# The second pair's gating and first combinations moved to the change of phase, and one weight operand rounded sooner

### What does this kernel compute?

```python
W = weights[condition]
y = jnp.einsum('bct,bcd->bdt', x, W)             # x: 128 x 64 x 1024
xf = y.reshape(-1, 1024)                         # 8192 rows
top_vals, top_idx = jax.lax.top_k(xf @ Wr.T, 16)
G = zeros((N, 64)).at[rows, top_idx].set(softmax(top_vals))
h = jnp.einsum('nd,krd->nkr', xf, A)             # 64 experts x rank 16
out = jnp.einsum('nkr,kdr->nd', h * G[:, :, None], B)
return x + out * 2.0
```

### What does the change do?

VectorE's `gate(1)`, `combine(1, S1)` and `combine(1, S2)` move from behind the first pair's fifth addition to directly behind the last combination of pair 0, ahead of `weights_lo(1, 5)`. The wait in `combine(1, S1)` for all seven lo parts of pair 0 becomes a wait for four of them. `add(0, 4)` and `add(0, 5)` go some operations further back. ScalarE's `weights_hi(1, 5)` and `operand_hi(0, 4)` move from behind the first phase's last copy out of PSUM to between its second and third.

```diff
@@ ScalarE, in the loop of the last product of the first phase
+                                elif m == 1:
+                                    weights_hi(1, 5)
+                                    operand_hi(0, 4)
                                 elif m == 3:
                                     gates_out(q)
...
-            weights_hi(1, 5)
-            for j in range(4, PROD):
+            for j in range(5, PROD):
                 operand_hi(0, j)
@@ VectorE, combine
-                        dve.wait_ge(d_lod, PROD * q)
+                        dve.wait_ge(d_lod, PROD * (q - 1) + (4 if q == 1 else PROD))
@@ VectorE, change of phase
-                        if j == 6:
-                            weights_lo(1, 5)
+            gate(1)
+            combine(1, S1)
+            combine(1, S2)
+            weights_lo(1, 5)
             operand_lo(0, 4)
             add(0, 0)
             operand_lo(0, 5)
@@
                 add(0, j)
             weights_lo(1, 6)
-            add(0, 4)
-            gate(1)
-            combine(1, S1)
-            combine(1, S2)
             operand_lo(1, 0)
             operand_lo(1, 1)
-            add(0, 5)
+            add(0, 4)
             operand_lo(1, 2)
             combine(1, S3)
             operand_lo(1, 3)
             combine(1, S4)
             operand_lo(1, 4)
+            add(0, 5)
             operand_lo(1, 5)
             operand_lo(1, 6)
             add(0, 6)
```

### What does the profiler show before the change?

How to read it: one execution, slowest core, us unless ns; L and a number is a source line. 1 busy time by engine, 2 the same in 40 slices (tenths; PEclk the granted TensorE clock), 3 DMA queues, 4 the chain that set the end, 5 groups by cost and what they waited for, 6 DMA issues and landing times.

```text
span 1397.5 us, 25324 instructions
## 1 busy us (share of the span) xinstructions
PE 1378.5 (99%) x10184; PEld 1111.6 (80%) x10184; DVE 855.3 (61%) x1418; ACT 453.1 (32%) x665; POOL 72.2 (5%) x134
## 2 busy tenths in 40 slices
PE   6999999999999999999999999999999999999999
PEld 5787787877877878778778778888888888888887
DVE  4882743635616537355269687666777666777664
ACT  4545334333343253333444422212222212222211
POOL 2200102002002011020000000000000000000000
PEclk9999999999999999999999999999999999999999
DMA  7215424143352153331447766666666666666651
GB/s 264 99 45 180 139 99 143 48 166 106 108 174 84 52 187 110 121 123 63 170 141 267 280 220 233 209 212 225 225 228 220 219 210 225 221 231 228 211 207 61
DMA packets 157683, 236.02 MB, mean 169 GB/s; under 512 B 9982, under 2 KB 120446, under 8 KB 156030
## 3 DMA queue, kind: packets, MB, share of 16 engines
q1 hardware_dynamic: 153118, 231.31, 47.7%
q0 software_dynamic: 3840, 1.97, 0.5%
q10 hardware_dynamic: 608, 1.11, 0.2%
HBM read 156.76 MB, written 77.59 MB: 168 GB/s over the span
## 4 chain that ended last, share of the span: by engine, by line
PE 95%; DVE 2%; ACT 1%; issue 1%; SPq 1%; DMA 0%; DVEq 0%; ACTq 0%
PE bank_a L1194 25%; PE chain_a L1233 24%; PE bank_bc L1194 19%; PE chain_c L1233 12%; PE chain_b L1233 6%; PE bank_bc L1127 4%; PE bank_bc L1145 4%; ACT b L588 1%; DMA w_f<-in_L_ffn_A 0%; DVE p L908 0%; DVE op L934 0%; DVE io L945 0%; DVE b L839 0%; ACT w L619 0%; PE bank_bc L1153 0%
## 5 line engine op out<-in xcount | busy, mean ns | idle before, releaser
L1233 PE MATMUL chain_a<-w,op 128*128 128x512 f32 x1536 | 364.5, 389 | 2.3 <-DVE io L945 1.6
L1194 PE MATMUL bank_a<-slot,w 128*128 128x512 f32 x1536 | 362.4, 392 | 0.4 <-ACT w_f L563 0.4
L1233 PEld LDWEIGHTS chain_a<-w,op 128*128 128x128 f32 x1536 | 287.9, 188 | 63.3 <-DVE io L945 2.4
L1194 PEld LDWEIGHTS bank_a<-slot,w 128*128 128x128 f32 x1536 | 285.4, 188 | 61.4 <-issue 1.4
L1194 PE MATMUL bank_bc<-slot,w 128*128 128x512 f32 x1152 | 268.4, 391 | 0.0
L1194 PEld LDWEIGHTS bank_bc<-slot,w 128*128 128x128 f32 x1152 | 215.1, 188 | 50.7 <-issue 6.5
L1233 PE MATMUL chain_c<-w,op 128*128 128x512 f32 x768 | 184.5, 389 | 0.0
L1233 PEld LDWEIGHTS chain_c<-w,op 128*128 128x128 f32 x768 | 144.1, 188 | 29.9
L945 DVE TENSOR_TENSOR io<-chain_a,io 128x512 f32<-128x512 f32 x128 | 88.2, 689 | 119.1 <-PE chain_a L1233 118.9
L668 ACT ACTIVATE op<-p 128x512 fp32r<-128x512 f32 x96 | 57.1, 627 | 303.1 <-DVE p L908 240.4
L772 DVE TENSOR_TENSOR slot<-b,slot 128x1024 fp32r<-128x1024 f32 x32 | 39.2, 1224 | 183.8 <-ACT slot L595 183.8
(11 more groups left out here) (69 smaller groups left out, 906.2 us busy)
## 6 DMA issues: line engine op xcount, KB each, us to landing
x_in<-in_x SPq DMA_DIRECT2D x64, 512.0 KB, 4.6
p<-h_dram SPq DMA_DIRECT2D x32, 1024.0 KB, 7.8
gt<-g_dram SPq DMA_DIRECT2D x256, 128.0 KB
io<-in_x SPq DMA_DIRECT2D x32, 1024.0 KB, 5.3
out<-io SPq DMA_DIRECT2D x31, 1024.0 KB, 3.9
h_dram<-out_t SPq DMA_DIRECT2D x96, 256.0 KB, 2.1
h_dram<-out_u SPq DMA_DIRECT2D x8, 1024.0 KB, 5.0
b_stage<-in_L_ffn_B SPq DMA_DIRECT2D x8, 512.0 KB, 4.1
```

The costliest lines, as they stand in the source:

```text
L1194: last = nc.tensor.matmul(up_bank(j, m), w7[j][:, a, c, m * P:(m + 1) * P], o[:, b, c % 2, :], start=(first and c == 0 and i == 0), stop=( ...
L1233: last = nc.tensor.matmul(chain_of(q, j), o[:, a, kt, :], w[:, b, kt, :], start=(first and kt == 0 and i == 0), stop=(kt == HK - 1 and i = ...
```

### How fast was the old version?

| what | value |
|---|---|
| median of three runs | 1399.8 us |
| profiled execution | 1399.2 us |
| its span | 1397.5 us, TensorE clock granted in full |
| PE (TensorE matmul) busy | 1378.5 us (99%) |
| DVE (VectorE) busy | 855.3 us (61%) |
| ACT (ScalarE) busy | 453.1 us (32%) |
| PE's share of the chain that ended last | 95% |
| matmuls of the second phase, bank `chain_a` (L1233) | 364.5 us, idle before them 2.3 us |
| first product of the second phase starts | at 781.5 us |

### What was predicted before the run?

TensorE was taken to bound the kernel, busy 1378.5 of 1397.5 us. Nearly all 3.17 us of its stops should go: 1399.8 - 3.1 = 1396.7 us; predicted 1396.8 us, range 1396.0 to 1398.8.

### Did it help?

Change in run time: -0.25%.

The changed kernel takes 1396.35 us, the median of nine runs (1395.84 to 1397.23), against 1399.8 us of the kernel before in nine runs (1398.91 to 1400.8). The ratio is 0.9975, with a 95% interval of 0.9967 to 0.9984: 2.2 to 4.6 us faster. The profiled execution took 1396.85 us, span 1395.1 us, the TensorE clock granted in full as before.

A forecast was written before the change was run, and what follows sets the result against it.

The forecast's parts named there:

- faster by over 0.2%: Outcome for the whole kernel's time, against the kernel before at 1399.8 us; given chance 0.52.
- within 0.2%: Outcome that the kernel's time stays within 0.2% of the kernel before; given chance 0.45, with slower at 0.03.
- Two stops: TensorE's large stops before 787.93 and 808.56, both laid on VectorE being late; 3.17 us lost with a small one.
- the first stop: TensorE before its third product at 787.93: the first addition stands behind a subtraction waiting for ScalarE's sixth rounding.
- The sixth operand's rounding: ScalarE at the change of phase: moves from 782.38 to about 778.5, its load asked for at 771.3, taking 7.1 us.
- The strongest way to a slower kernel: Sixth operand's load lands 4 us late, copies and last weights follow late, seventh product stops longer: 1401.5 us; slower 0.03.
- The tight place: Seventh product of the second phase: its addition ends at about 797.5, TensorE gets there at 798.0; some tenths may remain.

### Why was the prediction right?

**The main cause.** In the kernel before, TensorE's only stops in the second phase were at its beginning, where VectorE was late, and they cost 3.17 us. Twelve products, from the second one of the phase on, took 35.81 us there and take 32.64 us in the changed kernel, which is 2.72 us each without a pause. The times fell by 3.45 us, from 1399.8 to 1396.35. Before the change VectorE stood idle for 6.33 us at the change of phase (the hole), waiting for ScalarE to round a weight operand, and was then late with its additions. The change filled the hole with work that came later anyway, and moved the rounding forward. The larger loss, 2.23 us, hung on 2.28 us of work, the second pair's gating: with ScalarE's part of the change alone (the earlier rounding) the twelve products took 34.87 us, and with the gating moved into the hole beside it 32.64 us, at a median of 1396.42 us. With VectorE's part of the change alone (the gating and two combinations in the hole, a finer wait and two later additions) the kernel took 1397.25 us, 2.4 us less than the kernel before.

The rows of the kernel before, the first pair's first addition, the last addition of that pair with the second pair's first, and the third, smaller stop:

```profile
787.14 0.68 DVE L945 TENSOR_TENSOR io<-chain_a,io 128x512 f32<-128x512 f32 x1
807.00 1.51 DVE L945 TENSOR_TENSOR io<-chain_a,io 128x512 f32<-128x512 f32 x2
814.61 3.01 PE L1233 MATMUL chain_a<-w,op 128*128 128x512 f32 x12 [0.32 <-DVE io L945]
```

The third product started at 787.93, the tenth at 808.56, each within 0.2 us of the end of the addition that it needed.

**The bound and the sum held.** The prediction took as the gain only what the start times of TensorE's products showed as lost, 3.17 us, and not the 6.33 us of VectorE's hole nor the 3.66 us of work put into it. It forecast 1396.8 us and a gain just past 0.2%; measured were 1396.35 us and 0.25%, within the stated range of 1396.0 to 1398.8. The chances of "faster by over 0.2%" and "within 0.2%" were nearly even, and the measured interval (0.16% to 0.33%) also spans that bound, so the times don't settle on which side of it the change lies.

**Two stops with two causes.** The prediction laid the first stop on a subtraction that waited for ScalarE and stood ahead of the first addition. With ScalarE's part alone that stop vanished and the second stayed whole (1.30 us idle before the tenth product, 1.25 us in the kernel before); with VectorE's part alone it was the other way round (0.67 us idle before the third product, none later). The traces of the two give 0.94 us for the first and 2.23 us for the second with the small one behind it, together the 3.17 us. The Trainium skill, on its page "PSUM — Partial Sum Buffer", section "Engine vs sequencer instructions", says that the queues of ScalarE and VectorE are strictly first in, first out. By that rule an addition can't pass a subtraction that stands ahead of it and waits, and the traces agree: in the kernel before TensorE had gone from the first product to the second at 784.37, but the first product's addition started only at 787.14, behind a subtraction that had begun at 784.33.

**A load slower than forecast, without a price.** The sixth operand's rounding was forecast at about 778.5 and started at 780.48. Three differences make up the 2 us: the load had been put at about 771.3, but the kernel before issued it at 771.68; this execution lay 0.82 us later; and the load took 8.0 us from its issue, not 7.1. VectorE therefore stood 0.83 us in the hole, where the forecast had no wait. It cost nothing: the first addition started at 785.45, when the first product had only just ended (782.33 + 3.03 = 785.36), and was done 1.8 us ahead of its need. The strongest way to a slower kernel in the prediction went on from a late load to the two copies out of PSUM behind it, to the last weights and to a stop of the seventh product. Those copies came 4.1 and about 1.9 us later than before, where about 2.5 us was forecast, and the last weights' rounding started 2.2 us later (790.60 against 788.36). It ended at 792.52, 1.6 us before VectorE came to subtract at 794.16, so no product stopped for it.

**The tight place was where it was forecast.** The addition that the seventh product waits for was forecast to end 0.5 us before TensorE is there. It ended at 798.25 against 798.79.

**What was said too broadly.** The prediction named gating and combinations together, 3.66 us, as what had to move; the gating alone, 2.28 us, sufficed to take away the stops. And it treated the stretch up to 820.18 as all that the change touches. The loads of the fourth pair's gates, which hang on the first pair's last addition, were not looked at. In the changed kernel they came in time, but in the profiled executions of three of the four variants run beside it they didn't, and TensorE stopped for 0.58 to 1.39 us. That the changed kernel was spared is no merit of the prediction.

### What carries over to other kernels?

When one engine is busy 99% of the span, count the gain of a reordering by that engine's start times (products at a fixed distance, and how much more the stretch takes), not by the idle time of the engine that is reordered. An idle stretch ahead of a wait is a place for work that comes later anyway, if its inputs have landed; move the largest single piece first, as it may be enough. After moving work, look beyond the stretch at what the last operation of it releases; here it was a chain of transfers.

### What was not expected: the fourth pair's gates hang on the first pair's last addition

The transfer queue issues in order: the store of the first pair's output (which waits for its last addition), the reload of that buffer (which waits for the store to land), then the fourth pair's h and gates. An early last addition therefore starts those loads early. The queue of the changed kernel (SPq is SyncE's; 803.69 is the store, 807.59 the reload, 821.47 the second pair's store):

```profile
803.69 0.39 SPq L434 DMA_DIRECT2D out<-io  x1
807.59 0.37 SPq L420 DMA_DIRECT2D io<-in_x  x1
808.01 0.57 SPq L407 DMA_DIRECT2D p<-h_dram  x1
808.67 7.53 SPq L391 DMA_DIRECT2D gt<-g_dram  x8
821.47 0.39 SPq L434 DMA_DIRECT2D out<-io  x1
```

and of the kernel with ScalarE's part of the change alone:

```profile
806.57 0.38 SPq L434 DMA_DIRECT2D out<-io  x1
...
811.56 7.80 SPq L391 DMA_DIRECT2D gt<-g_dram  x8
822.68 0.39 SPq L434 DMA_DIRECT2D out<-io  x1
830.48 0.37 SPq L420 DMA_DIRECT2D io<-in_x  x1
```

and of the kernel before, with VectorE's gating of the fourth pair:

```profile
807.71 0.38 SPq L434 DMA_DIRECT2D out<-io  x1
...
812.70 7.22 SPq L391 DMA_DIRECT2D gt<-g_dram  x8
823.82 0.38 SPq L434 DMA_DIRECT2D out<-io  x1
...
826.78 2.29 DVE L908 TENSOR_TENSOR p<-p,gt 128x2048 f32<-128x2048 f32 x1 [0.21 <-DMA gt<-g_dram]
```

From the store's issue to the moment when VectorE comes to the fourth pair's gating there are 20.5 us in the changed kernel (803.69 to 824.14) and 20.4 us with VectorE's part alone, and in neither did VectorE wait for the gates. With 18.9 us (ScalarE's part alone, 806.57 to 825.43) it waited 2.56 us, with about 19.0 us (ScalarE's part and the gating alone in the hole) 2.15 us, with about 19.5 us (the changed kernel with its two additions put back) 1.75 us. TensorE's later stop was 1.39, 0.97 and 0.58 us in these three, each time about 1.2 us less than VectorE's wait, so a wait of up to about 1.2 us should cost nothing (an estimate from these three). In the kernel before VectorE waited 0.21 us and TensorE didn't stop.

The kernel before doesn't fit the order by this lead: it had 18.9 us too. What orders all six traces is how soon the second pair's store follows the gates. From the end of the last gates' issue to that store there are 5.3 us in the changed kernel (816.20 to 821.47) and with VectorE's part alone, 3.9 us in the kernel before, 3.8 us with the additions put back, 3.5 us with the gating alone and 3.3 us with ScalarE's part alone (819.36 to 822.68). The store is slower in the same order: the reload that waits for it is issued 4.6 us behind it in the first two, then 5.5, 7.0, 7.4 and 7.8 us. So the store seems to run beside gates that are still under way. That each slows the other is only argued, as no run took the store away, and 3.9 against 3.8 us is a small difference for waits of 0.21 and 1.75 us.

So the place is near its limit, and its outcome may differ from one execution to the next, though only one execution of each kernel was profiled. The timed runs of the variant with the gating alone go from 1396.16 to 1399.15 us, three of ten above 1397.5 us; those of the changed kernel go from 1395.84 to 1397.23 us. It is left open whether the later place of two additions and the two combinations in the hole earn something there: the medians of the variants without them (1396.2 and 1396.42 us) don't differ from the changed kernel's 1396.35 us beyond the noise, and three long runs of one variant are too few to say.
